# Carried sums from blended states held as the stationary operand, a drain in halves, and first loads on one queue

## What was changed

Each half of the sequences gets its own buffer of blended states. In `carried` the blended state, 128 decays x 128 channels, is the stationary operand and the 16 powers are the moving one; the product is channels x time at once, so `carried_T`, the copy on ScalarE and the padded table of powers are gone. Carried sums stand at the end of the pass in three groups (the first half's, and the second half's in two). The drain has functions of its own that work on two pairs of sequences at a time, and stores each half by itself. The first loads that ScalarE's queue issued, except the blend weights, are issued by SyncE. `front_gate` and `tail_w1` are split into two calls that stand one behind the other. `SEQ // 2` is 4, `NK - 1` is 3, `EH` is 2, `L` is 16.

```diff
-        carrypow = sb("carrypow", [P, 3 * L])
-        blended = sb("blended", [P, 2, 2, NK - 1, E])
-        carry = sb("carry", [P, NK - 1, E])
+        blended = [sb(f"blended{h}", [P, 2, 2, NK - 1, E]) for h in range(2)]
...
# SyncE: first loads
             sp.dma_start(cols[:], cols_d).then_inc(cols_loaded, 16)
+            load_xT(0)
+            sp.dma_start(wn1[:], wn1T_d.rearrange("(k c) e -> c k e", c=P)).then_inc(hidden_loaded, 16)
             sp.dma_start(wg_raw, wgT_d.rearrange("(a k c) e -> c a k e", a=2, c=P)).then_inc(gate_loaded, 16)
+            for w, src in ((wn2[0:H, :], wn2T_d), (wn2[H:2 * H, :], wn2T_d)):
+                sp.dma_start(w, src).then_inc(mod_loaded, 16)
...
# SyncE: last stores
-            one_pass(DRAIN)
-            sp.wait_ge(stored, 16 * TILES)
+            for h in range(2):
+                two = slice(2 * h, 2 * h + 2)
+                sp.wait_ge(out_ready, PAIRS * (TILES - 1) + 2 * (h + 1))
+                sp.dma_start(pair_rows(out_d, TILES - 1)[:, two, :], z[:, two, :]).then_inc(stored, 16)
+            sp.wait_ge(stored, 16 * (TILES + 1))
...
# TensorE
-            def carried(s, h):
...
-                    return pe.matmul(bank[2 * L * at:2 * L * (at + 1), col:col + E], carrypow[:, L * (1 - b):L * (3 - b)],
-                                     blended[:, q, b, k, :], start=(b == 0), stop=(b == 1))
...
+            def carried(s, i):
+                h = min(i, 1)
+                fill_dve(s.dve("carryT", i))
+                for g in ((0, 1, 2), (0, 1), (2,))[i]:
+                    pe.wait_ge(dve_taken, s.dve(f"state{h}", 2 * g + 1) + 1)
+                    for c in range(2):
+                        q, k = (g, c) if g < 2 else (c, NK - 2)
+                        for b in range(2):
+                            for e in range(EH):
+                                at = ((e * (NK - 1) + k) * SEQ // 2 + 2 * q + b) * L
+                                last = pe.matmul(v_bank(s, "carryT", i)[:, at:at + L], blended[h][:, q, b, k, e * P:(e + 1) * P],
+                                                 pows[:, 1:L + 1], start=True, stop=True)
+                last.then_inc(dve_filled, 1)
...
-                heavy(carried, 0)
                 heavy(states, 1, 0)
                 tail(tail_w2, 1)
                 front(front_soma, 1)
...
                 heavy(lag_banks, 1, 8, 9)
-                heavy(carried, 1)
                 for i in range(3):
-                    heavy(carried_T, i)
+                    heavy(carried, i)
...
-            one_pass(DRAIN)
+            drain_temporal(0)
+            drain_temporal(1)
+            drain_out(0)
+            drain_out(1)
+            drain_yT(0)
+            drain_w1(0)
+            drain_yT(1)
+            drain_w2(0)
+            drain_w1(1)
+            drain_w2(1)
...
# ScalarE
-            def carried(s, i):
...
-                act.activation(carry[:, 2 * i, :], a_bank(s, "carry", i)[:, 0:E], ACT.Copy)
-                act.activation(carry[half, 1, :], a_bank(s, "carry", i)[half, E:2 * E], ACT.Copy).then_inc(act_taken, 1)
...
-            act.dma_start(wn1[:], wn1T_d.rearrange("(k c) e -> c k e", c=P)).then_inc(hidden_loaded, 16)
-            act.dma_start(xT[:], xT_d[:, 0:TOK].rearrange("(k p) t -> p k t", p=P)).then_inc(xT_loaded, 16)
-            for h in range(2):
-                act.dma_start(wn2[h * H:(h + 1) * H, :], wn2T_d).then_inc(hidden_loaded, 16)
...
# VectorE: blended_states
-                    if h == 1:
-                        dve.wait_ge(act_filled, s.act("carry", 0) + 1)
...
# VectorE: add_carried
+                half, chunks = ((0, (0, 3)), (1, (0, 2)), (1, (2, 3)))[i]
+                rows_h = SEQ // 2 * L
+                to = sums[:, :, half * rows_h:(half + 1) * rows_h, 1 + chunks[0]:1 + chunks[1]]
+                frm = v_bank(s, "carryT", i)[:, 0:EH * (NK - 1) * rows_h]\
+                    .rearrange("c (e k r) -> c e r k", e=EH, k=NK - 1)[:, :, :, chunks[0]:chunks[1]]
                 dve.tensor_tensor(to, to, frm, ALU.add).then_inc(dve_taken, 1)
```

More of the change, by code:

```diff
@@ L49 @@
 RING, ACT_RING, XBANKS = 4, 2, 2
+HALF = TOK // 2
 def fills(text):
@@ L62 @@
 ACT_FILLS = fills("""
-    n1:0 grows:0-1 n2:0-1 yT:0-1 w1:0-1 soma:0 carry:0 soma:1 carry:1
+    n1:0 grows:0-1 n2:0-1 yT:0-1 w1:0-1 soma:0-1
 """)
@@ L232, in build @@
         lagw_raw = prod[:, PRODS // 2:, :].rearrange("d s t -> d (s t)").rearrange("d (j c) -> d j c", c=E)
-        blended = sb("blended", [P, 2, 2, NK - 1, E])
-        raw = blended[:].rearrange("c a b j e -> c (a b j e)")
+        blended = [sb(f"blended{h}", [P, 2, 2, NK - 1, E]) for h in range(2)]
+        raw = blended[0][:].rearrange("c a b j e -> c (a b j e)")
         wg_raw = raw[:, 0:2 * EH * E].rearrange("c (a k e) -> c a k e", a=2, e=E)
         ws_raw = raw[:, 2 * EH * E:3 * EH * E].rearrange("c (k e) -> c k e", e=E)
-        carry = sb("carry", [P, NK - 1, E])
         gate = sb("gate", [P, EH, TOK])
@@ L273, in build @@
         hidden_loaded = sem("hidden_loaded")
+        mod_loaded = sem("mod_loaded")
         blend_loaded = sem("blend_loaded")
@@ L308, in build, with by_chunk_step, in_time @@
         LAG_ADDS = 2 * (2 * (LAGS - 2) + 1)
[L310 to L315, removed]
+        def by_chunk_step(ap, b=SEQ):
+            return ap.rearrange("c (b p k) -> c b k p", b=b, k=NK)
+        def in_time(ap, b=SEQ):
+            return ap.rearrange("c (b k p) -> c b k p", b=b, k=NK)
         def flat(ap):
@@ L321, in pair_rows, with drain_bank @@
             return dram[bass.ds(n * TOK, TOK), :].rearrange("(p t) c -> t p c", p=PAIRS)
+        def drain_bank(h, e):
+            return xbank[e] if h == 0 else vbank[(DRAIN.phases[1] + e) % RING]
         block = ctx.enter_context(nc.Block())
-        HIDDEN_LOADS, IDS_LOADS, CONST_LOADS = 3, 3, 4
+        MOD_LOADS, IDS_LOADS, CONST_LOADS = 2, 3, 4
         @block.sync
@@ L455, in lag_bank, with front_gate @@
                 last.then_inc(dve_filled, 1)
-            def front_gate(s, e):
+            def front_gate(s, e, part):
+                bank = xbank[e]
+                col = slice(e * P, (e + 1) * P)
+                if part == 1:
+                    for k in range(EH):
+                        last = split_matmul(bank[:], lambda a: wg[:, a, 0, k, col], lambda a: xs[:, a, k, :, 0:T], False,
+                                            k == EH - 1)
+                    last.then_inc(held_filled, 1)
+                    return
                 if e == 0:
@@ L564, in tail_yT, with tail_w1 @@
                 last.then_inc(act_filled, 1)
-            def tail_w1(s):
-                pe.wait_ge(act_taken, s.act("yT", 1) + 1)
-                pe.wait_ge(w1_loaded, 16 * SEQ * s.n)
-                for h in range(2):
[L571 to L577, removed]
+            def tail_w1(s, h):
+                if h == 0:
+                    pe.wait_ge(act_taken, s.act("yT", 1) + 1)
+                    pe.wait_ge(w1_loaded, 16 * SEQ * s.n)
+                fill_act(s.act("w1", h))
+                for i in range(2):
+                    p = 2 * h + i
+                    for k in range(EH):
+                        last = pe.matmul(a_bank(s, "w1", h)[:, i * P:(i + 1) * P], w1[:, p, k, :],
+                                         yT[:, k, p * P:(p + 1) * P], start=(k == 0), stop=(k == EH - 1))
+                last.then_inc(act_filled, 1)
             def tail_w2(s, h):
@@ new lines, in drain_temporal @@
+            def drain_temporal(h):
+                pe.wait_ge(dve_taken, DRAIN.v0 - 2 * (1 - h))
+                pe.wait_ge(out_ready, PAIRS * (DRAIN.n - 1))
+                for e in range(EH):
+                    for k in range(EH):
+                        last = pe.matmul(drain_bank(h, e)[:, 0:HALF], wt[:, k, e * P:(e + 1) * P],
+                                         flat(temporal[1 - DRAIN.par][:, k, h * SEQ // 2:(h + 1) * SEQ // 2, :]),
+                                         start=(k == 0), stop=(k == EH - 1))
+                    last.then_inc(held_filled, 1)
@@ new lines, in drain_out, with drain_yT @@
+            def drain_out(h):
+                pe.wait_ge(gs_ready, EH * (DRAIN.n - 1) + EH * (h + 1))
+                for i in range(2):
+                    p = 2 * h + i
+                    for k in range(EH):
+                        last = pe.matmul(xbank[h][:, i * E:(i + 1) * E], gs[:, k, p * P:(p + 1) * P], wo[:, k, :],
+                                         start=(k == 0), stop=(k == EH - 1))
+                last.then_inc(held_filled, 1)
+            def drain_yT(h):
+                pe.wait_ge(y_ready, PAIRS * (DRAIN.n - 1) + 2 * (h + 1))
+                fill_act(DRAIN.a0 + 2 * h)
+                for e in range(EH):
+                    for i in range(2):
+                        last = pe.transpose(abank[(DRAIN.phases[0] + 2 * h) % ACT_RING][:, e * HALF + i * P:e * HALF + (i + 1) * P],
+                                            y[:, 2 * h + i, e * P:(e + 1) * P], ident[:])
```

(140 more changed lines are left out.)

39 lines of the change are left out of this document (6 added, 33 removed).

## The program it belongs to

```python
# block 1: gates, a decaying sum for each of D = 128 decays, blended over the decays
ctx = causal_ema(x, tau_ctx)
gated = x * sigmoid(concat([x, ctx]) @ Wg.T + bg)
mod = 0.5 + sigmoid(gelu(x @ Wn1.T + bn1) @ Wn2.T + bn2)              # [b, t, D]
traces = vmap(lambda tau, m: causal_ema(gated * m[..., None], tau))(tau_raws, moveaxis(mod, -1, 0))
temporal = einsum('dbtc,dc->btc', traces, softmax(blend, axis=0))
out = (gelu(x @ Wsoma.T + bsoma) * sigmoid(temporal @ Wtemp.T + btemp)) @ Wout.T
x = x + layernorm(out) * gamma + beta
# block 2: an adapter chosen by each sequence's language
h = relu(x @ W1[ids] + b1[ids])
v = x + h @ W2[ids] + b2[ids]
x = x + layernorm(v) * gamma2[ids] + beta2[ids]
```

## Baseline

| | |
|---|---|
| median of 3 runs | 875.04 us (874.84 to 875.34) |
| profiled execution, its own time | 871.53 us |
| its span in the profile | 869.7 us |
| TensorE matmul / weight load, busy | 792.8 us (91%) / 590.4 us (68%) |
| VectorE, busy | 638.2 us (73%) |
| GpSimd, busy | 567.3 us (65%) |
| ScalarE, busy | 335.7 us (39%) |
| chain that ended last, by engine | TensorE 75%, VectorE 13%, issue 8%, ScalarE 2% |
| mean granted TensorE clock | 0.988 |

### One profiled run, no edit

How to read it: one execution, slowest core, us unless ns; L and a number is a source line. 1 busy time by engine, 2 the same in 40 slices (tenths; PEclk the granted TensorE clock), 3 DMA queues, 4 the chain that set the end, 5 groups by cost and what they waited for, 6 DMA issues and landing times.

```text
span 869.7 us, 17621 instructions
## 1 busy us (share of the span) xinstructions
PE 792.8 (91%) x4809; PEld 590.4 (68%) x4809; DVE 638.2 (73%) x1410; ACT 335.7 (39%) x667; POOL 567.3 (65%) x648
## 2 busy tenths in 40 slices
PE   5999999898898989989899997989979899998973
PEld 3767767676676857768577775767757677776742
DVE  6877867877677776867768677677867878677754
ACT  7524435243433523435234441434424334441312
POOL 4848668494775838658385673957649395674843
PEclk9999999999999999999999999999999999999996
DMA  3231131423314132141321314123140331313231
GB/s 109 74 109 38 49 122 37 117 68 85 86 44 134 40 107 83 34 139 31 110 77 49 121 39 125 54 64 106 47 141 29 95 99 48 122 40 98 68 99 62
DMA packets 79018, 69.60 MB, mean 80 GB/s; under 512 B 40291, under 2 KB 66670, under 8 KB 78958
## 3 DMA queue, kind: packets, MB, share of 16 engines
q1 hardware_dynamic: 78110, 68.20, 26.8%
q10 hardware_dynamic: 848, 0.79, 0.3%
HBM read 60.57 MB, written 8.39 MB: 79 GB/s over the span
## 4 chain that ended last, share of the span: by engine, by line
PE 75%; DVE 13%; issue 8%; ACT 2%; DVEq 1%; ACTq 0%
PE vbank L420 15%; PE xbank L420 10%; PE vbank L603 8%; PE abank L618 7%; PE xbank L554 7%; PE xbank L544 6%; PE vbank L453 5%; DVE blended L1182 4%; PE abank L575 4%; PE abank L420 3%; PE abank L563 2%; PE abank L502 2%; PE xbank L587 2%; PE vbank L634 2%; PE abank L533 1%
## 5 line engine op out<-in xcount | busy, mean ns | idle before, releaser
L960 POOL TENSOR_TENSOR temporal<-temporal,prod 128x480 f32<-128x480 f32 (+14 forms) x480 | 352.0, 733 | 211.8 <-DVE prod L1076 174.2
L420 PE MATMUL vbank<-mods,lagw 128*128 128x512 f32 (+8 forms) x864 | 225.3, 377 | 13.2 <-DVE temporal L1074 9.6
L420 PEld LDWEIGHTS vbank<-mods,lagw 128*128 128x128 f32 x864 | 142.5, 192 | 42.1 <-issue 22.6
L1074 DVE TENSOR_TENSOR prod<-vbank,g 128x480 f32<-128x480 f32 (+7 forms) x256 | 136.5, 533 | 28.7 <-PE vbank L453 23.4
L1182 DVE TENSOR_TENSOR blended<-vbank,bw 128x512 f32<-128x512 f32 x192 | 122.8, 682 | 7.2 <-PE vbank L603 5.0
L603 PE MATMUL vbank<-grows,modrows 64*128 64x256 f32 x768 | 108.9, 402 | 3.9 <-DVE blended L1182 2.0
L420 PE MATMUL xbank<-xs,wg 128*128 128x512 f32 x360 | 92.7, 406 | 0.6 <-DVE y L1141 0.5
L603 PEld LDWEIGHTS vbank<-grows,modrows 64*128 64x128 f32 x768 | 66.2, 186 | 38.1 <-issue 22.5
L453 PE MATMUL vbank<-mod,lagw_far 128*128 128x32 f32 (+6 forms) x448 | 91.6, 286 | 0.0
L618 PE MATMUL abank<-blended,carrypow 128*32 128x256 f32 x768 | 61.7, 383 | 24.4 <-DVE blended L1182 24.4
L453 PEld LDWEIGHTS vbank<-mod,lagw_far 128*128 128x128 f32 x448 | 81.4, 191 | 3.0
(11 more groups left out here) (119 smaller groups left out, 1218.1 us busy)
## 6 DMA issues: line engine op xcount, KB each, us to landing
rows<-in_rows SPq DMA_DIRECT2D x128, 192.0 KB, 3.4
w<-in_w SPq DMA_DIRECT2D x256, 64.0 KB, 2.7
xn<-in_x SPq DMA_DIRECT2D x16, 512.0 KB, 3.5
out_dram<-y SPq DMA_DIRECT2D x16, 512.0 KB, 3.1
xT<-in_xT SPq DMA_DIRECT2D x15, 512.0 KB, 3.7
blended<-in_wgT SPq DMA_DIRECT2D x1, 512.0 KB, 4.8
xT<-in_xT ACTq DMA_DIRECT2D x1, 512.0 KB, 6.7
blended<-in_wsT SPq DMA_DIRECT2D x1, 256.0 KB, 6.0
```

Of the source, the lines that this page charges most:

```text
L420: last = pe.matmul(out, w(a), x(b), start=start and i == 0, stop=stop and i == 2)
L960: pool.tensor_tensor(to, to, frm, ALU.add).then_inc(lags_added, 1)
L1074: last = dve.tensor_tensor(to[:, :, NK * j:T], bank[:, :, NK * j:T], g[s.par][:, e, :, 0:T - NK * j], ALU.mult)
```

## A guess before measuring

The prediction took TensorE to bound the kernel and summed 875 + 29 (new products) - 28 (idle given back) - 5 (drain) - 1 (first loads) = 870 us, with a range of 860 to 886 us.

## Timing with the edit

Slower: a run takes 27.7% more time than it did.

The changed kernel takes 1115.97 us (median of 4 runs, 1114.46 to 1119.86) against 874.94 us before (4 runs): the ratio is 1.277, with an interval of 1.273 to 1.281. It is 241 us slower. The span in the profile grew from 869.7 to 1112.6 us.

What follows compares the result with a forecast made beforehand.

Steps and rivals of the forecast that it cites:

- That TensorE bounds the kernel: Whole kernel: TensorE is busy for over nine tenths of the span, and the carried sums are its own work.
- That a tile has 96 records with as many weight loads: Carried sums: 48 products of a 128x128 stationary operand with 16 moving columns, in two records each, per tile.
- The price of a record, 0.07 us: Carried sums: read from a 32-column product; 96 records make 6.7 us, 1.8 us more a tile, 29 us in sixteen.
- The case against it: Carried sums: records with full weight loads run at 0.135 us, 13.0 us a tile, near 971 us; chance of slower 0.30.
- That 28 us of idle time come back: Before the carried sums, now at the end of the pass: 28 of the 33 us of TensorE idle are given back.
- That drain and first loads give 6 us: Adapter by halves at the end overlaps about 5 us; ScalarE no longer issuing four loads first saves about 1 us.
- The cover that was forecast: End of the pass: the first 48 records (3.4 us) cover the 1.55 us wait seen before the second half.

## Afterwards

### Why the prediction was wrong

The main cause of the outcome: each of the new float32 products loads a full 128-column stationary operand, in two records, for only 16 moving columns. A record costs 0.107 us at full clock because of that load. And in the row of 96 such records of a tile TensorE's granted clock falls to half and stays there, although the engine is never idle in it, so that most records cost 0.213 us. With the old carried sums put back and all else kept the kernel took 868.33 us, against 1115.97 us; so the new sums cost the whole loss, and more.

The account, between the profile of the kernel with the old sums put back (span 864.7 us, TensorE busy 792.9 us) and the changed one (1112.6 and 1057.1 us): the span grows by 248 us, TensorE's busy time by 264 us, and its idle time falls by 16 us. Of the busy time, 1536 records at the full-clock price of 0.107 us are 164 us, against 62.9 + 17.5 = 80.4 us for the old products and transposes: 84 us. The remaining 319.5 - 164 = 155 us of the products are the lost clock. Another 25 us are untouched code that runs behind the stretch while the clock is still down: the 512-column lag products went from 30.1 to 40.3 us, the 480-column ones from 26.1 to 35.0 us, and the transposes of the modulation from 10.1 to 15.9 us. Set against the forecast of 870 us, which was 246 us short, the price of a record makes some 55 us, the clock 180 us, and idle time that did not come back 12 us.

Point by point:

- **That TensorE bounds the kernel** held. VectorE and GpSimd kept their busy times and simply waited longer; VectorE's adds of carried sums waited 269.9 us for the new products.
- **That a tile has 96 records with as many weight loads** held: 1536 in sixteen tiles.
- **The price of a record, 0.07 us, is the step of the sum that failed.** It was read from the starts of two short products between a 512-column product and a transpose. In a row, 46 records took 4.90 us at full clock: 0.107 us. That mis-sized term alone turns 6.7 us a tile into 10.3 and the cost of the new form from 29 into 84 us, to a time near 925 us, outside the range. The rows of the weight loads in the same place of the trace before, which the prediction did not read, had the better price: the two loads begin at 429.01 us and the next group's at 429.25 us, 0.12 us each, and the first begins 0.21 us ahead of its product, behind a long stream.

```profile
429.01 0.40 PEld L453 LDWEIGHTS vbank<-mod,lagw_far 128*128 128x128 f32 x2
429.22 0.30 PE L453 MATMUL vbank<-mod,lagw_far 128*128 128x32 f32 x2
429.25 0.50 PEld L522 LDWEIGHTS vbank<-ident,mod 128*128 128x128 f32 x4
```

- **The clock was not in the prediction at all**, nor in the case put against it. I carried a price at full clock into a stretch of a new kind. It ran at half clock, wholly or for the most part, in every tile: 20.48 us for 96 records in one of them. It is the larger part of the miss, about 180 us.
- **The case against it** (0.135 us a record, 971 us) had the right mechanism, that a full load for every short record sets the pace, and got a chance of under one in three. Its price was above the 0.107 us measured at full clock, and even so it was 145 us short, for the clock was missing there as well.
- **That 28 us of idle time come back** held in part. The waits before the carried sums fell from 33.4 to 5.0 us, but those of the state products for VectorE's blended states rose from 3.9 to 27.7 us: the wait moved forward. All of TensorE's idle time fell by 16 us against the kernel with the old sums, and 9.6 of them are another wait, that of the 416-column lag products for VectorE's adds, which went from 9.8 to 0.2 us. The cover that was forecast brought back little.
- **That drain and first loads give 6 us** held as a number: with these alone the kernel is 0.9% faster (0.6 to 1.2%, 5 to 11 us), and the drain is 5.5 us shorter in the profile. The way there was in part luck. The 3.78 us of the adapter's first product, of which half was to be overlapped, were themselves taken at half clock (a granted clock of 0.50 from 853.5 to 857.3 us); with the drain in halves the same 16 records took 1.16 + 1.05 us at full clock, and the 8 of the second product 1.13 + 1.13 us in place of 3.02 us. So some 2.3 of the 5.5 us are the clock and not overlap. At the start the first front product came 1.8 us earlier, but the drain began 0.5 us later than before, so the profiles show nothing left of it.

What the tests say of the two halves of the cause. With the moving columns raised from 16 to 64 a record cost nearly the same (0.113 us at full clock, 0.216 us at half), so the stream is hidden. With 32 of the 128 channels held, the same 1536 records took 65.9 us and the kernel 850.84 us; with 64 held, 162.2 us. A record cost 0.107, 0.058 and 0.033 us at full clock with 128, 64 and 32 channels held, and 0.213, 0.107 and 0.054 us at half. The load sets the price.

With 128 moving columns behind loads of the same number and size the mean clock was 0.977 and the kernel took 955.41 us; with 64 columns, in the same order, 0.834 and 1109.22 us; with 16, 0.831 and 1115.97 us. So with 128 columns moved the clock stayed up or came back, and with 16 or 64 it stayed down. That it is their number and not their values is not shown, for the 128 columns came from another table.

The columns moved do not settle by themselves when the clock falls. In the first tile no idleness precedes it: TensorE was busy 5.04 of the 5.07 us before the stretch, and with 16 moving columns the clock still fell 4.6 us into it, while with 64 or 128 columns it stayed full for all 96 records. In thirteen later tiles it fell within 0.7 us of the first product, behind waits of 1.75 and 0.35 us for VectorE in the tile at 595 us. With 128 columns it fell there too, in eleven of sixteen tiles, up to 1 us before the first product, and came back within the stretch. The kernel before waited 1.55 us ahead of its last sums and its mean clock was 0.988, so a wait of that kind alone does not do it either.

The page "TensorE: Matmul & The Clock Gate" of the Trainium skill, section "LDWEIGHTS (loading the stationary operand)", puts a load at its number of columns over 1.2, in ns, whatever its rows: 107 for 128 columns, 53 for 64 and 27 for 32. At full clock the traces agree for 128, with 0.107 us, and lie somewhat above it for 64 and 32, with 0.058 and 0.033 us; at half clock they had 0.213 us for 128, and the measurement decides. An estimate by that page's figure is 10.2 us for the 96 loads of a tile before any clock is lost, and with it the forecast would have been "slower".

The same page of the Trainium skill, "TensorE: Matmul & The Clock Gate", section "What's actually happening", gives the half clock as the state of an idle engine. In the first tile it came without idleness, and in the stretch at 595 us, with a wait of 1.75 us ahead of it, it stayed at 0.51 while TensorE was busy 20.46 of 20.50 us. The measurement decides.

What stays open: how much of the early fall in the later tiles is owed to the waits ahead of them. No run here takes those waits away, or separates them from chance in the timing.

### What to carry to other kernels

Before you make the large operand the stationary one, count weight loads and not moved columns: here 16 columns moved behind each 128-column float32 load cost 319.5 us where 256 columns behind a 32-column load had cost 61.7 us, with half as many loads, and the transposes behind them 17.4 us. Take the price of an instruction from a row of its kind, as long as the one you plan, and not from two records between other ones. And ask what clock that row will have: a weight load keeps TensorE busy in the profile, but in this kernel a stretch that was mostly loads ran at half clock and handed that clock on to the code behind it.

### What the hardware showed that I had not expected

- The granted clock fell to half, and stayed there, with TensorE's matmuls and loads back to back: 20.46 of 20.50 us busy at a clock of 0.51. With 128 moving columns, taken from another table, behind loads of the same number and size it was 0.977 on average.
- More work made the kernel faster: eight times the moved columns took it from 1115.97 to 955.41 us (1109.22 us with four times as many).
- At half clock the weight load of 128 columns takes twice as long too, 0.213 us in place of 0.107 us; that of 64 columns 0.107 us. The load's time doubles with the lost clock, as that of the products does.
- The lower clock outlasts its cause: the 3.20 us behind the stretch at 595 us, in which untouched lag products ran, were all at 0.50.
